# The fourth layer's row map: bias as a product on TensorE, leaky maximum as a sum with a relu, two pairs of banks

### What does this kernel compute?

```python
def _L3_gnn_ref(node_features, edge_features, edge_index, w_W, w_b, ew_W, ew_b, a_W, a_b):
    lrelu = lambda x: jax.nn.leaky_relu(x, negative_slope=0.2)
    h = lrelu(node_features @ w_W + w_b)          # 6250 x 256: the row map
    edge_h = lrelu(edge_features @ ew_W + ew_b)
    h_i, h_j = h[tgt], h[nbr]
    e_ij = jnp.concatenate([h_i, h_j, edge_h], axis=-1) @ a_W + a_b
    ...                                            # softmax over the edges of a node
    out = segment_sum(alpha * h_j, tgt)
    return lrelu(out)
```

### What does the change do?

The bias of the row map is split on GpSimd into three bf16 parts in partitions 0, 32 and 64 of a tile that is zero elsewhere. A product of a tile of ones with it opens each sum in PSUM. ScalarE writes 0.8 relu(y) into h, and DVE adds 0.2 y to it, in place of the sum with the bias and the leaky maximum. Batches take banks 4, 5 and 6, 7 in turn. The weights are loaded behind the third layer's first column map instead of behind its last turn.

```diff
@@ SyncE
-            sp.wait_ge(sem["back_psum"], NB)
+            sp.wait_ge(sem["z_psum"], ZB["2b"])
             load_weights(a["L3_gnn_w_W"], None, (a["L3_gnn_w_b"], aw[0:D], aw[D:2 * D]))
@@ GpSimd, between fetch_list_3() and gather(3)
+            def split_last_bias():
+                pool.wait_ge(sem["listed"], 3 * UC)
+                pool.wait_ge(sem["weights_in"], WEIGHTS[3])
+                rows, whole, part, rest = bias16[:, 0, :], bc[:, 0, :], term[:, 0, :], left[:, 0, :]
+                linked(pool.memset(rows, 0.0), 8)
+                linked(pool.tensor_copy(part, whole), 9)
+                linked(pool.tensor_copy(rows[0:1, :], part[0:1, :]), 10)
+                linked(pool.tensor_tensor(rest, whole, part, ALU.subtract), 11)
+                linked(pool.tensor_copy(part, rest), 12)
+                linked(pool.tensor_copy(rows[32:33, :], part[32:33, :]), 13)
+                linked(pool.tensor_tensor(rest, rest, part, ALU.subtract), 14)
+                pool.tensor_copy(rows[64:65, :], rest[64:65, :]).then_inc(sem["split_ready"], 1)
@@ ScalarE
-            batches(act, copy_xT(3, "y_psum", YB[3]))
+            def relu_rows(b, q, nt):
+                wait(act, sem["y_psum"], b + (YB[3] + 1))
+                y = psf[:, 512 * (4 + 2 * q):512 * (4 + 2 * q) + nt * D].rearrange("p (t d) -> p t d", d=D)
+                nc.scalar.activation(tiles(ht, b, nt)[:, :, 0:D], y, ACT.Relu, scale=1.0 - SLOPE).then_inc(sem["h_relu"], 1)
+            staggered(act, copy_xT(3, "y_psum", YB[3]), relu_rows)
@@ TensorE
                 wait(pe, sem["xT_sbuf"], b * 2 + (XS[3] + 2))
-                rows_out(b, nt, lambda k, j: xT[:, q, k, j * P:(j + 1) * P], 0, 4, YB[3])
+                rows_out(b, nt, lambda k, j: xT[:, q, k, j * P:(j + 1) * P], 0, 4 + 2 * q, YB[3] - 1, bias16[:, 0, :])
+            pe.wait_ge(sem["split_ready"], 3)
             each_batch(node_rows)
@@ VectorE
-            h_step = norm_steps("h_step", 2)
+            h_step = norm_steps("h_step", 1)
             def node_rows(b, q, nt):
                 wait(dve, sem["y_psum"], b + (YB[3] + 1))
                 h = tiles(ht, b, nt)[:, :, 0:D]
-                rows_from(4, b, nt, h, over_batch(bc[:, 0, :], nt), "y_used")
+                y = psf[:, 512 * (4 + 2 * q):512 * (4 + 2 * q) + nt * D].rearrange("p (t d) -> p t d", d=D)
+                wait(dve, sem["h_relu"], b + 1)
+                v.scalar_tensor_tensor(h, y, SLOPE, h, ALU.mult, ALU.add).then_inc(sem["y_used"], 1)
                 wait(dve, sem["y_used"], b + (YB[3] + 1))
-                h_step(b, v.scalar_tensor_tensor(h, h, SLOPE, h, ALU.mult, ALU.max))
```

More of the change, by code:

```diff
@@ L376, in gnn_program @@
           ln_step2 ln_step3 job_step1a job_step1b job_step1c job_step0b job_step3b stats_may act_may rows_done scale_ready acc_scaled bn_in
-          bn_var bn_sqrt bn_scale bn_applied back_psum back_used s1_ready h_step c_psum
+          bn_var bn_sqrt bn_scale bn_applied back_psum back_used s1_ready h_step h_relu c_psum
           c_ready ht_ready ev_ready ne_ready mask_logit t_psum max_ready bias_ready
@@ L682, in _ @@
             fetch_list_3()
+            split_last_bias()
             gather(3)
@@ L1687, in rank_src @@
                 rank_block(0, block, BLOCKS[block] * SC * SG, BLOCKS[block + 1] * SC * SG)
-            def rows_from(bank, b, nt, into, add, signal):
-                src = psf[:, 512 * bank:512 * bank + nt * D].rearrange("p (t d) -> p t d", d=D)
-                v.tensor_tensor(into, src, add, ALU.add).then_inc(sem[signal], 1)
             tile_counts(0, 0)
@@ L1960, in _ @@
             scales_1(z)
-            def over_batch(vec, nt):
-                return vec.rearrange("p (o d) -> p o d", o=1).to_broadcast([P, nt, D])
             dve.wait_ge(sem["acc_zeroed"], 2 * NJ)
@@ L2027, in _ @@
             batches(dve, node_rows)
-            dve.wait_ge(sem["h_step"], 2 * NB)
+            dve.wait_ge(sem["h_step"], NB)
             v.tensor_scalar(s1[:, :], s1[:, :], col[:, AB:AB + 1], None, ALU.add).then_inc(sem["s1_ready"], 1)
```

### What did one profiled run look like?

How to read it: one execution, slowest core, us unless ns; L and a number is a source line. 1 busy time by engine, 2 the same in 40 slices (tenths; PEclk the granted TensorE clock), 3 DMA queues, 4 the chain that set the end, 5 groups by cost and what they waited for, 6 DMA issues and landing times. The chain is left out here.

```text
span 5538.4 us, 74823 instructions
## 1 busy us (share of the span) xinstructions
PE 4052.3 (73%) x15858; PEld 2751.6 (50%) x15858; DVE 3567.6 (64%) x11605; ACT 1420.9 (26%) x4446; POOL 3859.1 (70%) x4035
## 2 busy tenths in 40 slices
PE   5956892038777787777777767777777578888887
PEld 4634661025555454555555545555554445555554
DVE  9888887125555555566666645555554767787877
ACT  2111110000000000000000022222224356777776
POOL 0777777777777777777777757777773077777774
PEclk8978995569999998988888889999998789999999
DMA  4322330023333333333333333333331133444444
GB/s 115 85 50 63 80 88 20 2 59 111 112 111 112 111 110 106 107 111 110 111 109 110 106 90 105 105 105 105 105 105 49 52 104 109 111 114 111 112 113 74
DMA packets 257403, 521.52 MB, mean 94 GB/s; under 512 B 88218, under 2 KB 128622, under 8 KB 257140
## 3 DMA queue, kind: packets, MB, share of 16 engines
q0 software_dynamic: 179984, 423.92, 27.8%
q1 hardware_dynamic: 77155, 94.66, 5.9%
HBM read 483.72 MB, written 34.57 MB: 94 GB/s over the span
## 5 line engine op out<-in xcount | busy, mean ns | idle before, releaser
L661 POOL DMA_INDIRECT ZT<-table,meta_dst x1616 | 1549.9, 959 | 719.2 <-issue 339.0
L661 POOL DMA_INDIRECT ZT<-table,meta_src x1568 | 1490.0, 950 | 516.7 <-issue 320.7
L1799 DVE TENSOR_TENSOR ACC<-ps,ACC 128x256 f32 x2352 | 998.6, 425 | 812.1 <-PE ps L1182 539.1
L1182 PE MATMUL ps<-ZT,xT 128*128 128x256 f32 x4704 | 1280.3, 433 | 306.1 <-DMA ZT<-table,meta_src 230.2
L1182 PEld LDWEIGHTS ps<-ZT,xT 128*128 128x128 f32 x4704 | 1025.6, 221 | 584.2 <-DMA ZT<-table,meta_src 185.1
L1197 PE MATMUL ps<-ident 128*128 128x512 f32 x2418 | 1174.3, 618 | 96.5 <-DVE X L2106 49.3
L620 POOL DMA_INDIRECT rec_src<-ZT x800 | 785.0, 981 | 364.2 <-issue 239.9
L1197 PEld LDWEIGHTS ps<-ident 128*128 128x128 f32 x2418 | 448.7, 196 | 530.9 <-issue 238.8
L2106 DVE SCALAR_TENSOR_TENSOR X<-X,corr,ps 128x256 f32 x832 | 397.7, 478 | 132.5 <-PE ps L1192 58.5
L1144 PE MATMUL ps<-ewW,xT 128*128 128x256 f32 x1600 | 452.7, 385 | 0.0
L1192 PE MATMUL ps<-ZT,xT 128*128 128x256 f32 x1664 | 402.1, 391 | 48.3 <-ACT xT L934 21.5
(11 more groups left out here) (415 smaller groups left out, 4431.4 us busy)
## 6 DMA issues: line engine op xcount, KB each, us to landing
ACC<-in_edge_attr SPq DMA_DIRECT2D x200, 240.0 KB
ZT<-table,meta_dst POOLq DMA_INDIRECT x1616
ZT<-table,meta_src POOLq DMA_INDIRECT x1568
rec_src<-ZT POOLq DMA_INDIRECT x800
table<-X SPq DMA_DIRECT2D x98, 128.0 KB
table<-ZT SPq DMA_DIRECT2D x49, 128.5 KB
table<-z SPq DMA_DIRECT2D x12, 512.0 KB
out<-X SPq DMA_DIRECT2D x48, 128.0 KB
```

Source lines behind the costliest of these rows:

```text
L661: pool.indirect_dma_start(rows[:, s % depth, 0:width], None, table[layer], bass.IndirectOffsetOnAxis(ap=ids[:, s, 0:1].bitcast(I32), axis= ...
L1182: nc.tensor.matmul(slot_sum(j), sel[:, k % 2, j, :], ring[:, (2 + k) % RG * G + j, 0:D], start=True, stop=True).then_inc(sem["summed"], 1)
L1799: v.tensor_tensor(dst, slot_sum(j), dst, ALU.add).then_inc(sem["added"], 1)
```

### How fast was the old version?

| | |
|---|---|
| median of three runs | 5523.72 us (5523.15 to 5524.79) |
| the profiled execution, its own time | 5540.18 us |
| its span | 5538.4 us |
| row map, first turn to last row sum | 4342.5 to 4426.3 us of the span |
| in 4376 to 4418 us: PE, DVE, ACT busy | 31.4, 37.9, 7.5 of 42 us |
| granted clock: 4290 to 4342, 4342 to 4352, 4352 to 4418 us | 0.50, 0.55, 1.00 |
| attention stage, 4445 to 5538.4 us: PE, DVE, ACT, POOL busy | 894, 841, 775, 787 of 1093 us |

### Faster or slower?

Run time stayed within half a per cent, up by 0.11%.

The changed kernel takes 5530.79 us (median of 40 runs, 5526.14 to 5534.52), the kernel before 5523.79 us (40 runs, 5517.9 to 5527.84). The ratio is 1.0011, 95% interval [1.0006, 1.0016]: 6 to 7 us slower.

What follows compares the result with a forecast made beforehand. TensorE's serial chain was taken to become the row map's limit in place of DVE. Terms +2.2 + 0.8 - 2.0 - 0.6 = +0.4 us on 5523.7 gave 5524 us, 5518 to 5530 in 8 of 10 cases.

Steps and rivals of the forecast that it cites:

- The split of the bias sits on GpSimd while it idles: On GpSimd: the bias is split while that engine has nothing else to do; no time was added to the sum.
- ScalarE's first copy behind the last turn-back: Row map's start: weights already there, so ScalarE's first copy moves from 4344.49 to 4342.46, the end of its normalization: -2.0 us.
- first batch, its bias products at half clock: Row map's first batch: its four added bias products on TensorE run at half clock, estimated at +0.8 us.
- ten periods: Row map's steady batches: period grows from 6.01 to 6.23 us, ten times, +2.2 us.
- tail behind it: Row map's end: last full batch waits for copy and relu (+1.1), one pass less there (-1.3) and in short one (-0.4): -0.6 us.
- TensorE becomes the limit: Row map: TensorE turns, waits for ScalarE's copy and multiplies in series, setting a period of 6.23 us; two banks buy nothing.
- DVE paced all of batches 1 to 11: Row map before the change: DVE's reading of the one pair of banks paces TensorE, ten periods of 6.01 us.
- The earlier weights: Row map's start: weights there long before, so TensorE can turn at once and ScalarE's first copy comes earlier, -2.0 us.
- effect on the attention stage: Attention loop: TensorE's earlier start and shorter waits lift the clock earlier, better phase, 5510 us; faster by over 0.2% given 4%.

Runs made afterwards that it cites:

- run 3: Not a label of a run: the words are part of "eight instructions that run 3 ms later", the split's instructions on GpSimd, later than the scatters.
- the control: The kernel before, with no edit, run and traced again beside the other kernels on one chip: 5522.71 us, ratio 1.0001 [0.9992, 1.001].

### Why was the prediction right, but for GpSimd's scatters?

**The outcome.** The forecast was 5524 us, 5518 to 5530 us in 8 of 10 cases, and no difference beyond 0.2%; the kernel takes 5530.8 us against 5523.8 us, ratio 1.0011 [1.0006, 1.0016]. That is within 0.2%, but 6 to 7 us slower where +0.4 us had been summed: the kernel before (5523.7 us) times the ratio is 5529.8 us, just inside the range, and the median itself lies 0.8 us above its end. That it stayed within 0.2% is luck: the sum has no term for what happened, and it happened to be small beside 5.5 ms. Nearly all of it (5.9 of 6.5 us on one chip) comes from one step, the last and least examined: "The split of the bias sits on GpSimd while it idles", so costs nothing.

**Main cause of the 6 to 7 us: with the split in the program, GpSimd's 800 scatters of the edge records take 969 ns instead of 958 or 959 ns each in the median.** A scatter here is an indirect DMA that GpSimd issues, one instruction each. The split runs for 4.3 us at 4234 us, in 218 us in which GpSimd has nothing else to do, and costs nothing there. The scatters run from 143 to 1176 us and are not touched by the change. In the three traces of kernels that have the split they start every 1274 ns (969 ns each); in the eight traces without it every 1263 to 1266 ns (958 to 962 ns). Among the executions whose gathers start every 1251 ns, the stretch of the scatters takes 1032.3 to 1033.6 us with the split and 1024.6 to 1026.4 us without. On one chip it was 1032.3 against 1026.4 us, +5.9 us, beside a timed difference of 5528.85 - 5522.31 = 6.5 us. The changed kernel without these eight instructions (and without the waits that go with them) ran at 5533.64 us beside 5536.41 us of the kernel before on the same, slower chip, ratio 0.9996 [0.9987, 1.0006], with scatters as before. The changed kernel without both the split and the bias products, at 5518.2 us, has them as before too. What the scatters lose goes straight into the total: on that one chip GpSimd is busy with them for 789.7 us instead of 783.8 us (987 and 980 ns each in the mean), and its idle time between them is the same, 363.6 and 363.5 us.

**What does not explain it.** An unused semaphore that renumbers the others: ratio 1.0001. The new semaphore moved behind all others: still 1.0013. Eight memsets at the end of GpSimd's stream: 1.0001. The bias products alone: 1.0002. Every engine's stream brought to the changed kernel's length: 1.0001. With the semaphore moved, GpSimd's compiled instructions up to the last scatter are the same bytes as before and yet 10 ns slower each. How eight instructions that run 3 ms later do this stays open: their kinds (bf16 casts and copies of single rows) or their place ahead of the last 832 gathers, which they move in the program, were not taken apart. The split was never put alone into the kernel before, so it is not shown that it does this without the rest of the change; and on no chip of the experiments did the changed kernel run beside one that leaves the split out of it. The Trainium skill, page "DMA: Bandwidth & Descriptors", section "SWDGE vs HWDGE vs iDMA", says that for DMAs issued from GpSimd a core of that engine runs code that computes the descriptors. The traces agree so far that each scatter keeps the engine busy for 0.96 us, but none of them shows what that code waits for.

**The row map itself: right, and even.** From the last turn-back to the last row sum it takes 90.5 us before and 90.1 us after (90.4 and 90.1 on the chip of the control). Term by term:

| term | forecast, us | measured, us |
|---|---|---|
| ScalarE's first copy behind the last turn-back, 8.7 before, 6.6 after | -2.0 | -2.1 |
| first batch, its bias products at half clock (first rows to second rows 8.37, then 8.99) | +0.8 | +0.6 |
| ten periods (60.1, then 61.5) | +2.2 | +1.4 |
| bias products in the last full batch | not counted | +0.4 |
| tail behind it, last turn to last row sum (8.7, then 8.0) | -0.6 | -0.7 |
| sum | +0.4 | -0.4 |

- That TensorE becomes the limit was right. Before, DVE's reading of the one pair of banks held it in eight batches; after, it waits only for ScalarE's copies, 1.2 us a batch, and DVE waits for the relu. With the bias products alone put into the kernel before, its period was already 6.19 us: DVE's saved pass and the second pair of banks buy next to nothing beside them.
- The period was taken from the first layer's row map, 6.23 us; it came out at 6.15 us. This is the mis-sized term in the map, and why it is shorter than in the first layer was not looked into.
- That DVE paced all of batches 1 to 11 before was read wrongly. The first three periods were 5.83 us each, with TensorE waiting for ScalarE's copy; the last six, in which DVE held it, were 6.11 us each. The sum took the mean of all ten, 6.01 us, and so was not hurt.
- The 0.6 us of the first batch are not the bias products alone, so that they came near the forecast is partly luck. The granted clock rises from 0.5 to 1.0 within this batch: 5.3 us behind its first product before, 5.9 us after, and 3.5 us in the changed kernel without its bias, where the batch took 7.5 us.
- The counter-test is the change without its bias: the period is 5.79 us, the map takes 84.9 us instead of 90.1, and the kernel 5518.2 us beside 5521.9 us, ratio 0.9993 [0.9983, 1.0002]. So the relu on ScalarE, the two pairs and the early weights together save 5.5 us of the map, and the bias products take 5.2 us of that back: 3.6 us in the ten periods (57.9, then 61.5) and 1.5 us in the first batch (7.5, then 9.0), where most is the later rise of the clock (2.4 us longer at half of it, an estimate of 1.2 us).
- The earlier weights let TensorE turn the first batch 4 us earlier, but only 2 us came through, since ScalarE was still normalizing. Right as argued.
- The feared or hoped-for effect on the attention stage did not come: from the first gather of the fourth layer to the end it is 1103.3 us in both kernels, traced on the same chip.

### What carries over to other kernels?

Look for what paces the program before costing a change by its own stage: here 3984 DMA issues keep GpSimd busy for 3.8 of the 5.5 ms, and 10 ns on 800 of them outweigh the sum of all that was done in the 90 us of the row map. Work put into an engine's idle time is not proved free by that: compare the unchanged instructions of that engine before and after. When two executions of one kernel can differ by more than the effect under study, compare stretch by stretch and by the duration of one unchanged instruction, and take a second trace of the kernel before: here the first one was 16 us above the timed runs and pointed the wrong way. A pass taken from one engine pays only until the next engine's chain is the limit, so adding work to that chain in the same change (0.36 us of bias products a batch) spends the gain.

### What did the runs show of the hardware that was not expected?

- One and the same GpSimd instruction with the same operands, the scatter, has a steady median duration that differs by program: 958 or 959 ns in six traces, 969 ns in the three with the split, at one and the same pace of the gathers (1251 ns).
- GpSimd's pace also differs by execution of one kernel: gathers every 1251 ns and scatters every 1264 ns in one trace of the kernel before, 1254 and 1266 ns in the other. One chip ran the kernel before mostly at 5533 to 5540 us and at times at 5527 us, the other two at 5516 to 5528 us.
- The queue named instruction, q8, moved 97 packets in the kernel before and 70 in the changed one, the difference lying in the attention stage (41 and 14), whose time did not change. It goes with the fourth layer's bias products on TensorE: 70 in all six traces of kernels that have them, with or without the split, 97 in the five without them. Why is not shown. Before:

```profile
q8 instruction: 97, 1.59, 0.1%
```

After:

```profile
q8 instruction: 70, 1.15, 0.1%
```
